# First graph stage on one core: one-hots, window sums and edge counts over 8 to 12 of a quad's 20 nodes, relation weights over 80 columns

## The chip, the core and the metric

The kernel runs on one core of a Trainium2 chip. The metric is the device time of one execution in microseconds (us). The core has the engines TensorE (PE, with its weight loads shown apart as PEld), VectorE (DVE), ScalarE (ACT), GpSimd (POOL) and SyncE (SP). They run side by side and meet at semaphores. The data are float32 but for the edge counts, which use bfloat16 one-hots.

## What is computed

A graph of 6250 nodes with 256 features has 206250 edges, sorted by destination, each with one of 8 relation types and a weight. Four layers follow each other: a graph layer, a mixture of experts, a graph attention layer, a second mixture of experts. The change touches the first graph layer only:

```python
def _L0_gnn_ref(h, weight, edge_src, edge_dst, edge_rel, edge_norm):
    N, in_feat = h.shape
    R = weight.shape[0]                                    # 8 relations
    msg = h[edge_src] * edge_norm[:, None]
    seg = edge_rel * N + edge_dst
    agg = jax.ops.segment_sum(msg, seg, num_segments=R * N)
    agg = agg.reshape(R, N, NUM_BASES, SUBMAT_IN)          # 8 blocks of 32
    W = weight.reshape(R, NUM_BASES, SUBMAT_IN, SUBMAT_OUT)
    out = jnp.einsum('rnbi,rbio->nbo', agg, W)
    return out.reshape(N, NUM_BASES * SUBMAT_OUT)

x = x + _L0_gnn_ref(_layernorm(x, axis=-1), L0_gnn_weight, src, dst, edge_type_8, edge_weight)
```

## The kernel before

The edges are cut into 1612 tiles of 128. Four tiles are a quad, sixteen a batch; there are 101 batches, and the first graph stage (`gnn0`) has one period for each. An edge's destination is at most 19 nodes behind the first destination of its quad, so a quad needs a window of NEAR = 20 nodes times 8 relations, which is CELLS = 160 columns.

For each tile POOL gathers the 128 source rows from HBM with one indirect DMA into `ring` (`gather`, L765). DVE makes a one-hot of 128 x 160, scaled with the edge weight (`one_hots`, L1020). PE multiplies the gathered rows, as the stationary operand of 128 columns, with that one-hot as the moving operand, in two halves of the features (`quad`, L922); a float32 matmul is two PE instructions, so a batch has 64 of them. DVE adds each quad's window from PSUM into `cells` at the quad's place in the batch (`add`, L1046). A batch's `cells` hold 148 nodes (P + NEAR) for each relation and half. In the next period PE multiplies the first 128 of these with the 8 relation weights (`weigh_one`, L905, 16 matmuls, 32 instructions), each placed behind an L922 matmul of the quads 2 and 3. The last one signals `done`. DVE then adds that window of 128 nodes to `acc` (`add_window`, L1038).

The order within a period is written out by hand for each engine. PE: the four quads, then the edge counts for the last graph stage (`count`, L960: 4 bfloat16 matmuls of up to 280 columns), and in some periods transposes (L943, L951). ACT: it waits for `done` of the batch before, casts the gather index of the batch three ahead (`stage_index`, L778), clears one `cells` buffer (L843) and does smaller copies. POOL: it waits for that index and issues the 16 gathers of a batch. DVE: `add` and the one-hots of two quads ahead for each quad, the pair one-hots for the counts (L1110), `add_window`, and once in four periods the layer norm of finished nodes (`norm`). The last three periods have no gathers to issue. Ahead of the stage, `edge_tables` makes the offsets and tests on DVE (`fits`) whether the edges keep to the windows; if not, a general path is run in place of the one described here.

A period is counted here from one cast of L778 to the next.

Of the kernel before, what the change touches and what calls it, by code (L numbers as in the profile page):

```python
# [31 lines left out]
P = 128  # L32
N = 6250
D = 256
# [41 lines left out]
CELLS = NEAR * RELS  # L76
CHUNK_X = 10
# [12 lines left out]
assert H * CELLS <= 512  # L90
assert BATCHES % 4 == 1
# [16 lines left out]
APART0, APART1 = P - NEAR, P - SLICE  # L108
# [73 lines left out]
def cols(start, n):  # L182
    return bass.ds(start, n)
# [69 lines left out]
def edge_tables(nc, k, g):  # L253
# [8 lines left out]
    with ExitStack() as ctx:  # L262
# [3 lines left out]
        def part_of(held, i):  # L266
# [12 lines left out]
                                    (("size", HEADS), ("bound", 1), ("fits", 10), ("flags", 3)))  # L279
# [6 lines left out]
        far_q, far_1 = a.sb("far_q", [P, 1]), a.sb("far_1", [P, 1])  # L286
# [150 lines left out]
        def _(dve):  # L437
            st = Steps(dve, s, 0, k)
            dve.memset(x[LAST_ROWS // 32 * 32:P, NODE_TILES - 1, :], 0.0).then_inc(cleared, 1)
            st.done(dve.memset(ones_c[:], 1.0))  # L440
            xs = Steps(dve, x_steps, 0, k)
# [90 lines left out]
            for q in range(QUADS):  # L532
# [3 lines left out]
            st.done(dve.tensor_scalar(k.base[:], apart_b[0:1, :, :].rearrange("p b q -> p (b q)"), 0.0, float(P),  # L536
                                      ALU.max, ALU.min))
            dve.wait_ge(taken_s, 4)
            st.then(dve.tensor_tensor(near, off_t[:], within, ALU.add))
            st.then(dve.tensor_reduce(far_q[:], near, AX, ALU.max))  # L540
# [3 lines left out]
            st.then(dve.scalar_tensor_tensor(far[:], far_q[:], float(P) / NEAR, far_1[:], ALU.mult, ALU.max))  # L544
# [12 lines left out]
            st.done(dve.tensor_reduce(fits[:, 5:6], due1[:], AX, ALU.min))  # L557
            st.done(dve.tensor_scalar(fits[:, 6:7], base_row[0:1, DENSE:DENSE + 1], float(FIX), None, ALU.is_ge))
# [122 lines left out]
def gnn0(nc, k, g):  # L681
# [5 lines left out]
    with ExitStack() as ctx:  # L687
        a = allocator(nc, ctx)
        ring, index = k.ring, k.index
        size = H * RELS * (P + NEAR)  # L690
        flat = [a.sb(f"cells{m}", [P, size])[:] for m in range(2)] + [k.spare[:, m * size:(m + 1) * size]
                                                                     for m in range(2)]
        cells = [v.rearrange("p (c n) -> p c n", n=P + NEAR) for v in flat]
# [19 lines left out]
        window_ps = banks[4][:, 0:H * P].rearrange("p (h n) -> p h n", h=H)  # L713
# [16 lines left out]
        def cells_of(m, *shape):  # L730
            n = int(np.prod(shape))
            if len(shape) == 1:
                return flat[m][:, 0:n]
            names = "abc"[:len(shape)]
            return flat[m][:, 0:n].rearrange(f"p ({' '.join(names)}) -> p {' '.join(names)}",
                                          **dict(zip(names[1:], shape[1:])))
        g_iota, g_hot, g_agg = cells_of(0, RELS * P), cells_of(1, RELS * P), cells_of(2, H, RELS, P)
        g_cols, g_rows = cells_of(3, 2 * H, P)[:, 0:H, :], cells_of(3, 2 * D)[:, D:2 * D]
# [3 lines left out]
        def share(p):  # L742

            return 2 * p * WIDTH, min(2, CHUNKS - 2 * p) * WIDTH

# [30 lines left out]
        def _(act):  # L776
# [48 lines left out]
            def period(b, m, n, j, p, mine, gathers, window, on_chip):  # L825
# [16 lines left out]
                if window:  # L842
                    act.copy(cells[(m - 1) % 4], zero[:].unsqueeze(2).broadcast_to([P, H * RELS, P + NEAR])  # L843
                             ).then_inc(cleared, 1)
# [53 lines left out]
        def _(pe):  # L898
# [4 lines left out]
            def weigh_one(m, i):  # L903
                h, r = i // RELS, i % RELS
                return pe.matmul(window_ps[:, h, :], k.wblk[:, h, r, :], cells[m][:, i, 0:P],  # L905
                                 start=(r == 0), stop=(r == RELS - 1))
# [6 lines left out]
            def quad(b, m, n, q, beside):  # L913
# [6 lines left out]
                for h in range(H):  # L920
                    for t in range(QUAD):
                        ins = pe.matmul(win[q][:, h, :], ring[:, m * BT + q * QUAD + t, h * P:(h + 1) * P],  # L922
                                        onehot[:, (q * QUAD + t) % HELD, :], start=(t == 0), stop=(t == QUAD - 1))
# [30 lines left out]
            def count(j, p):  # L954
# [4 lines left out]
                for t in range(QUAD):  # L959
                    ins = pe.matmul(banks[7][:, 0:n], low_hot[:, t, :], pair_hot[:, t, 0:n], start=(t == 0),  # L960
                                    stop=(t == QUAD - 1))
# [51 lines left out]
        def _(dve):  # L1013
            dve.memset(x[:], 0.0).then_inc(x_zeroed, 1)

            def one_hots(b, m, q):
                if q == 0:
                    dve.wait_ge(staged, b + 1)
                for t in range(q * QUAD, (q + 1) * QUAD):
                    ins = dve.tensor_scalar(onehot[:, t % HELD, :], k.cell[:], scal[m][:, OFF_KIND, t:t + 1],  # L1020
# [1782 lines left out]
```

## Time and profile before

| what | value |
|---|---|
| median of 3 runs | 5895.06 us (5890.69 to 5904.48) |
| profiled execution, its own time | 5908.03 us |
| its span, first to last instruction | 5906.3 us, mean granted clock 0.805 |
| PE busy | 4240.1 us, 72% |
| PE weight loads busy | 3423.1 us, 58% |
| POOL busy | 3090.9 us, 52% |
| DVE busy | 1857.5 us, 31% |
| ACT busy | 1109.4 us, 19% |
| L922, window sums | 6448 matmuls, mean 342 ns, 1428.9 us busy |
| L905, relation weights | 3232 matmuls in two groups, 404.3 and 417.1 us busy |

The page gives the busy time of each engine, the span in 40 slices, the DMA queues, the chain that ended last and the costliest groups. Matmuls are pipelined, so their durations overlap; what counts is the time from one start to the next. A clock of 1.00 is 2.4 GHz and one of 0.50 is 1.2 GHz. The first graph stage runs from about 100 to 2930 us. The first expert layer, the attention layer and the second expert layer follow it and aren't touched.

### The profile page before, as it was taken

How to read it: one execution, taken by the hardware profiler on the slowest of the kernel's cores; microseconds unless marked ns; L12 is line 12 of the kernel's file. 1: busy time of each engine (PE TensorE's matmuls, PEld its weight loads, DVE VectorE, ACT ScalarE, POOL GpSimd, SP SyncE). 2: the span in 40 equal slices, each digit the busy share in tenths (PEclk: the TensorE clock that was granted, in tenths of full speed). 3: DMA queues.
4: the chain of work that ended last, by engine and by line, in shares of the span. 5: the costliest groups of instructions: out<-in, count | busy, mean ns of one | idle time of the engine just before them, and what ended most of it. 6: DMA issues, size and time to landing. Idle time of an engine off the chain costs nothing. (4 is left out here: it accounts for less than half of the span.)

```text
span 5906.3 us, 69037 instructions
## 1 busy us (share of the span) xinstructions
PE 4240.1 (72%) x21342; PEld 3423.1 (58%) x21342; DVE 1857.5 (31%) x6511; ACT 1109.4 (19%) x2248; POOL 3090.9 (52%) x3233
## 2 busy tenths in 40 slices
PE   2666666666666666666699877877777777777778
PEld 1656555556556556655588754555555555555556
DVE  6333333333333333333366601212121212121212
ACT  2001100110110111110156401222222222222222
POOL 5555555555555555555222256656555555555652
PEclk7777777777777777777799887888888888888889
DMA  5222222222222222222221363333333333333331
GB/s 171 71 83 84 85 83 84 81 85 86 83 81 84 87 81 83 87 83 82 72 70 54 105 179 101 103 94 101 94 101 95 97 97 99 96 98 97 99 101 43
DMA packets 261449, 540.89 MB, mean 92 GB/s; under 512 B 59923, under 2 KB 135119, under 8 KB 261376
## 3 DMA queue, kind: packets, MB, share of 16 engines
q0 software_dynamic: 150672, 417.16, 24.9%
q10 hardware_dynamic: 70936, 75.36, 3.9%
q1 hardware_dynamic: 39768, 47.46, 2.6%
q8 instruction: 38, 0.62, 0.0%
q14 instruction: 35, 0.29, 0.0%
HBM read 480.63 MB, written 59.11 MB: 91 GB/s over the span
## 5 line engine op out<-in xcount | busy, mean ns | idle before, releaser
L765 POOL DMA_INDIRECT ring<-xn,index x1588 | 1504.0, 947 | 1277.9 <-ACT index L778 810.8
L1936 POOL DMA_INDIRECT ring<-table,index x1516 | 1452.6, 958 | 1005.1 <-ACT index L1952 571.4
L922 PE MATMUL bank<-spare,ring 128*128 128x160 f32 x6448 | 1428.9, 342 | 589.3 <-issue 529.2
L922 PEld LDWEIGHTS bank<-spare,ring 128*128 128x128 f32 x6448 | 1124.5, 222 | 687.1 <-issue 645.2
L2258 PE MATMUL bank<-ring,acc 128*32 128x264 f32 x3032 | 528.4, 487 | 475.3 <-issue 463.7
L2037 ACT ACTIVATE ework<-bank,bn 128x256 f32<-128x256 f32 x800 | 406.6, 560 | 1346.1 <-remote 813.1
L2258 PEld LDWEIGHTS bank<-ring,acc 128*32 128x32 f32 x3032 | 161.3, 123 | 782.8 <-issue 755.0
L905 PE MATMUL bank<-cells,wblk 128*128 128x128 f32 x1632 | 404.3, 322 | 238.7 <-issue 236.6
L905 PE MATMUL bank<-spare,wblk 128*128 128x128 f32 x1600 | 417.1, 342 | 160.0 <-issue 159.3
L1020 DVE TENSOR_SCALAR spare<-cell,scal 128x160 f32<-128x160 f32 x1612 | 496.8, 370 | 0.1
L778 ACT CAST index<-src_of 128x16 int32 (+1 forms) x100 | 20.4, 204 | 2514.2 <-PE bank L905 2410.2
L905 PEld LDWEIGHTS bank<-cells,wblk 128*128 128x128 f32 x1632 | 334.9, 231 | 266.8 <-issue 265.4
L2280 PE MATMUL bank<-acc,e_w 128*128 (+1 forms) x1600 | 465.2, 442 | 23.4 <-issue 15.4
L905 PEld LDWEIGHTS bank<-spare,wblk 128*128 128x128 f32 x1600 | 359.3, 253 | 180.2 <-issue 179.7
L2280 PEld LDWEIGHTS bank<-acc,e_w 128*128 128x128 f32 x1600 | 346.6, 223 | 146.1 <-issue 86.4
L2293 PE MATMUL bank<-ework,e_w 128*128 128x256 f32 x1600 | 398.0, 394 | 18.7 <-issue 12.0
L1046 DVE TENSOR_TENSOR cells<-cells,bank 128x320 f32 x203 | 99.1, 488 | 941.0 <-DMA ring<-in_edge_weight 730.7
L2305 PE MATMUL bank<-wo,ework 128*128 128x256 f32 x1600 | 382.1, 382 | 0.0
L2293 PEld LDWEIGHTS bank<-ework,e_w 128*128 128x128 f32 x1600 | 318.0, 199 | 72.6 <-issue 14.0
L1046 DVE TENSOR_TENSOR spare<-spare,bank 128x320 f32 x200 | 97.5, 488 | 827.6 <-DMA ring<-in_edge_weight 587.1
L2305 PEld LDWEIGHTS bank<-wo,ework 128*128 128x128 f32 x1600 | 305.9, 192 | 41.9
L2533 DVE SCALAR_TENSOR_TENSOR y<-bank,gate,y 128x256 f32 (+1 forms) x400 | 175.1, 479 | 436.2 <-PE bank L2305 171.8
(330 smaller groups left out, 3579.9 us busy)
## 6 DMA issues: line engine op xcount, KB each, us to landing
ring<-xn,index POOLq DMA_INDIRECT x1612
ring<-table,index POOLq DMA_INDIRECT x1516
sums<-acc ACTq DMA_DIRECT2D x101, 132.0 KB
counts<-panel ACTq DMA_DIRECT2D x72, 140.0 KB
table<-frow SPq DMA_DIRECT2D x24, 264.0 KB
nx<-in_x ACTq DMA_DIRECT2D x24, 256.0 KB
x<-nx ACTq DMA_DIRECT2D x24, 256.0 KB
fx<-x SPq DMA_DIRECT2D x24, 256.0 KB
```

The lines of the kernel that those rows point to most:

```text
L765: pool.indirect_dma_start(ring[:, m * BT + t, :], None, k.xn_d, bass.IndirectOffsetOnAxis(ap=index[m][:, t:t + 1], axis=0)).then_inc(got[m ...
L905: return pe.matmul(window_ps[:, h, :], k.wblk[:, h, r, :], cells[m][:, i, 0:P], start=(r == 0), stop=(r == RELS - 1))
L922: ins = pe.matmul(win[q][:, h, :], ring[:, m * BT + q * QUAD + t, h * P:(h + 1) * P], onehot[:, (q * QUAD + t) % HELD, :], start=(t == 0), ...
L1020: ins = dve.tensor_scalar(onehot[:, t % HELD, :], k.cell[:], scal[m][:, OFF_KIND, t:t + 1], scal[m][:, WEIGHT_KIND, t:t + 1], ALU.is_equal ...
L1046: dve.tensor_tensor(here, here, win[q].rearrange("p h (r n) -> p (h r) n", n=NEAR), ALU.add).then_inc(added, 1)
L1936: pool.indirect_dma_start(ring[:, par * BT + t, :], None, k.table1_d, bass.IndirectOffsetOnAxis(ap=index[par][:, t:t + 1], axis=0)).then_i ...
L2037: ins = act.activation(dst[:, e % 2, c, :], src[e % 2][:, c, :], ACT.Relu, scale=bn[:, i, q:q + 1], bias=bn[:, i + 1, q:q + 1])
L2258: ins = pe.matmul(win[q * SLICE:(q + 1) * SLICE, :], onehot[:, par * BT + t, :], ring[:, tile_at(par, t), :], start=(u == 0), stop=(u == Q ...
L2280: ins = pe.matmul(p1[e % 2][:, c, :], wa[:, e, h, c * P:(c + 1) * P], xt[:, cols(j % 2 * H + h, 1), :].rearrange("p a n -> p (a n)"), star ...
L2293: ins = pe.matmul(p2[e % 2][:, c, :], wb[:, e, h, c * P:(c + 1) * P], h1[:, e % 2, h, :], start=(h == 0), stop=(h == CH - 1))
L2305: ins = pe.matmul(py[e % 2][:, t * D:(t + 1) * D], h2[:, e % 2, h, t * P:(t + 1) * P], wo[:, e, h, :], start=(h == 0), stop=(h == CH - 1))
L2533: ins = dve.scalar_tensor_tensor(row, py[e % 2][:, t * D:(t + 1) * D], gate[:, cols(j % 2, 1), t, e:e + 1].rearrange("p a x -> p (a x)"), ...
```

## The change

Tile t of a quad now covers only its own part of the 20 nodes: 0 to 8, 2 to 12, 6 to 16 and 8 to 20. Its one-hot, its window sum and its edge counts are written over these nodes alone. In columns, L922 moves 64, 80, 80 and 96 in place of 160, and L960 moves 112, 140, 140 and 168 in place of 280. The batch's `cells` hold 80 nodes (WINDOW) in place of 148, so the relation weights move 80 columns in place of 128 and clearing takes 1280 elements in place of 2368. The number and order of PE's instructions stay as they are, and so do the 128 columns of weights that each matmul loads. `edge_tables` gets a few more instructions, which test that each tile keeps to its part; the arrays of the general path move to other addresses.

```diff
+PARTS = ((0, 8), (2, 12), (6, 16), (8, NEAR))
+WINDOW = 80
...
-APART0, APART1 = P - NEAR, P - SLICE
+APART0, APART1 = WINDOW - NEAR, P - SLICE
...
+            for u, (lo, hi) in enumerate(PARTS):
+                st.done(dve.memset(past_part[:, u:u + 1], float(NEAR - hi)))
+                st.done(dve.memset(from_part[:, u:u + 1], float(lo)))
...
+            real = within[0:1, 0:TILES].rearrange("p (q u) -> p u q", u=QUAD)
+            st.then(dve.tensor_reduce(least[:], real, AX, ALU.min))
             dve.wait_ge(taken_s, 4)
             st.then(dve.tensor_tensor(near, off_t[:], within, ALU.add))
-            st.then(dve.tensor_reduce(far_q[:], near, AX, ALU.max))
+            st.then(dve.tensor_reduce(far_q[:], near[:, 0:TILES].rearrange("p (q u) -> p u q", u=QUAD), AX, ALU.max))
+            st.then(dve.tensor_tensor(far_q[:], far_q[:], past_part[:], ALU.add))
+            st.then(dve.tensor_reduce(far[:], far_q[:], AX, ALU.max))
...
+            st.then(dve.tensor_tensor(least[:], least[:], from_part[:], ALU.is_ge))
+            st.done(dve.tensor_reduce(fits[:, 10:11], least[:], AX, ALU.min))
...
-        size = H * RELS * (P + NEAR)
+        size = H * RELS * WINDOW
...
+        def part_of(t, cells):
+            lo, hi = PARTS[t]
+            return cells.rearrange("p (r n) -> p r n", n=NEAR)[:, :, lo:hi]
+        def slots_of(t, cells):
+            lo, hi = PARTS[t]
+            return cells.rearrange("p (c n) -> p c n", n=WIDTH)[:, :, lo * CHUNK:hi * CHUNK]
...
-                    act.copy(cells[(m - 1) % 4], zero[:].unsqueeze(2).broadcast_to([P, H * RELS, P + NEAR])
+                    act.copy(cells[(m - 1) % 4], zero[:].unsqueeze(2).broadcast_to([P, H * RELS, WINDOW])
...
-                return pe.matmul(window_ps[:, h, :], k.wblk[:, h, r, :], cells[m][:, i, 0:P],
+                return pe.matmul(window_ps[:, h, :], k.wblk[:, h, r, :], cells[m][:, i, :],
...
-                        ins = pe.matmul(win[q][:, h, :], ring[:, m * BT + q * QUAD + t, h * P:(h + 1) * P],
-                                        onehot[:, (q * QUAD + t) % HELD, :], start=(t == 0), stop=(t == QUAD - 1))
+                        ins = pe.matmul(part_of(t, win[q][:, h, :]), ring[:, m * BT + q * QUAD + t, h * P:(h + 1) * P],
+                                        part_of(t, onehot[:, (q * QUAD + t) % HELD, :]), start=(t == 0),
+                                        stop=(t == QUAD - 1), skip_group_check=True)
...
-                    ins = pe.matmul(banks[7][:, 0:n], low_hot[:, t, :], pair_hot[:, t, 0:n], start=(t == 0),
-                                    stop=(t == QUAD - 1))
+                    ins = pe.matmul(slots_of(t, banks[7][:, 0:n]), low_hot[:, t, :], slots_of(t, pair_hot[:, t, 0:n]),
+                                    start=(t == 0), stop=(t == QUAD - 1), skip_group_check=True)
...
-                    ins = dve.tensor_scalar(onehot[:, t % HELD, :], k.cell[:], scal[m][:, OFF_KIND, t:t + 1],
-                                            scal[m][:, WEIGHT_KIND, t:t + 1], ALU.is_equal, ALU.mult)
+                    ins = dve.tensor_scalar(part_of(t % QUAD, onehot[:, t % HELD, :]), part_of(t % QUAD, k.cell[:]),
+                                            scal[m][:, OFF_KIND, t:t + 1], scal[m][:, WEIGHT_KIND, t:t + 1],
+                                            ALU.is_equal, ALU.mult)
...
-                here = k.acc[:, :, cols(base[0] + AHEAD0, P)]
+                here = k.acc[:, :, cols(base[0] + AHEAD0, WINDOW)]
...
+                        lo, hi = (CHUNK * n for n in PARTS[t])
+                        ins = dve.tensor_scalar(pair_hot[:, t, i * WIDTH + lo:i * WIDTH + hi], k.cell[:, lo:hi],
```

## Rows read from the trace of the kernel before

**Rows 1.** The page: the granted TensorE clock in tenths, 40 slices.
```profile
PEclk7777777777777777777799887888888888888889
```

**Rows 2.** Windows: us, busy of PE, PEld, DVE, ACT, POOL; PEclk, DMA, GB/s.
```profile
444.70:2863.10 2418.40, 1580.39 (x8773) 1435.94 (x8772) 856.79 (x3087) 255.59 (x454) 1302.82 (x1376) 0.76 0.28 84
```

**Rows 3.** The line L778 in the stage: one cast in each period.
```profile
L778 ACT CAST index<-src_of x87: 203/204/205, 444.7 to 2863.1; 128x16 int32 x86, 128x16 int32<-128x16 f32 x1
```

**Rows 4.** Windows of one period (columns as in rows 2).
```profile
1738.30:1746.70 8.40, 8.40 (x67) 8.29 (x65) 3.60 (x12) 3.14 (x5) 5.67 (x6) 1.00 0.30 87
1746.70:1761.20 14.50, 4.69 (x15) 3.12 (x14) 3.23 (x15) 0.00 (x0) 9.45 (x10) 0.64 0.34 99
1761.20:1764.50 3.30, 2.70 (x12) 2.88 (x13) 1.58 (x5) 0.00 (x0) 0.00 (x0) 0.50 0.00 0
1764.50:1766.40 1.90, 1.90 (x17) 1.85 (x17) 0.26 (x1) 0.04 (x1) 0.00 (x0) 1.00 0.00 0
```

**Rows 5.** Timeline of that period: start us, us, engine, line, operation, count [idle before].
```profile
1739.28 0.94 POOL L765 DMA_INDIRECT ring<-xn,index  x1 [8.73 <-ACT index L778]
...
1743.16 0.44 PE L922 MATMUL bank<-spare,ring 128*128 128x160 f32 x2
...
1743.66 0.44 PE L922 MATMUL bank<-spare,ring 128*128 128x160 f32 x2
...
1749.21 0.19 PEld L905 LDWEIGHTS bank<-cells,wblk 128*128 128x128 f32 x1 [0.55 <-issue]
...
1753.42 0.29 PEld L905 LDWEIGHTS bank<-cells,wblk 128*128 128x128 f32 x1 [1.11 <-issue]
1754.12 0.37 PE L905 MATMUL bank<-cells,wblk 128*128 128x128 f32 x1 [0.98 <-issue]
...
1758.02 0.95 POOL L765 DMA_INDIRECT ring<-xn,index  x1 [0.30 <-issue]
...
1762.71 0.74 PE L922 MATMUL bank<-spare,ring 128*128 128x160 f32 x2
...
1763.67 0.74 PE L922 MATMUL bank<-spare,ring 128*128 128x160 f32 x2
```

**Rows 6.** Windows: two periods to their last gather; the second's first 2.0 us.
```profile
1625.60:1647.50 21.90, 13.42 (x80) 11.29 (x77) 7.13 (x26) 3.15 (x5) 15.12 (x16) 0.79 0.35 98
1400.20:1402.20 2.00, 2.00 (x9) 1.57 (x7) 2.00 (x8) 2.00 (x2) 0.94 (x1) 0.50 0.12 36
1400.20:1422.10 21.90, 12.95 (x77) 11.43 (x74) 7.81 (x28) 3.15 (x5) 15.12 (x16) 0.73 0.34 99
```

**Rows 7.** Windows: a tail at the lower clock, and a short period.
```profile
1874.60:1880.70 6.10, 5.97 (x25) 5.84 (x26) 1.98 (x6) 0.00 (x0) 0.00 (x0) 0.51 0.00 0
1178.90:1203.50 24.60, 16.04 (x108) 14.28 (x106) 8.70 (x32) 3.24 (x5) 15.14 (x16) 0.82 0.30 88
```

**Rows 8.** Timeline: matmuls of 8 moving columns with 128 columns of weights.
```profile
3675.81 0.95 PE L2323 MATMUL bank<-wr,acc 128*128 128x8 f32 x8
```

**Rows 9.** Windows: the stage's start and end, when no gathers run.
```profile
159.90:176.40 16.50, 16.50 (x113) 16.50 (x114) 7.82 (x26) 0.00 (x0) 0.00 (x0) 0.89 0.00 1
2894.50:2912.00 17.50, 17.43 (x130) 17.39 (x131) 8.28 (x31) 3.50 (x3) 0.00 (x0) 0.91 0.08 27
```

**Rows 10.** Windows: the wait in a period in which DVE normalises.
```profile
1658.00:1663.20 5.20, 0.14 (x2) 0.00 (x0) 3.85 (x16) 0.00 (x0) 3.79 (x4) 0.90 0.34 102
```

**Rows 11.** Groups by line and form in the stage: count, busy us, mean ns.
```profile
L1020 DVE TENSOR_SCALAR spare<-cell,scal 128x160 f32<-128x160 f32 x1376 | 424.6, 371 | 0.0
```

**Rows 12.** Timeline ahead of the stage: DVE, POOL and PE.
```profile
68.35 1.89 DVE L540 TENSOR_REDUCE far_q<-spare 128x1 f32<-128x1664 f32 x1
...
92.30 0.26 DVE L590 COPY offs<-off_t 128x112 f32<-128x112 f32 x1
...
96.00 0.95 POOL L355 DMA_INDIRECT ring<-xn,index  x1 [0.30 <-issue]
...
159.90 0.64 PE L922 MATMUL bank<-spare,ring 128*128 128x160 f32 x1 [19.76 <-DVE spare L1020]
```

## What the change does to the time, predicted before it ran

> **What bounds the kernel now.** The granted clock in the page's slices is about 0.7 through the first graph stage and 0.8 to 1.0 behind it [rows 1]. So the stage is read by itself. L778 casts an index once in each period; 87 casts from 444.7 to 2863.1 us are 86 periods in 2418.4 us, 28.1 us each [rows 2, 3]. PE starts 8773 matmuls in them, 102 for each, and is busy in 65% of the stretch, POOL in 54%, DVE in 35% [rows 2]. No engine is full, so a period has to be opened in order of time.
>
> The period at 1738.2 us has three parts [rows 4]. For 8.4 us PE streams, 67 matmuls at 2.4 GHz. For 14.5 us it trickles, 15 matmuls with gaps that the timeline puts down to issue, to nothing it can name; single instructions stand 0.7 us or a multiple of it apart [rows 5]. For the last 5.2 us it streams again, 12 matmuls at 1.2 GHz and 17 at 2.4 GHz. The trickle goes with the gathers: POOL's sixteen run from 1739.28 to 1758.02 us [rows 5], and PE is back at its stream 3 us behind the last one. Where no gathers run, at the stage's start and end, PE streams without a break, 113 matmuls in 16.5 us and 130 in 17.5 us [rows 9]. What starves PE meanwhile the profile doesn't show, and I don't need to know: about 80 matmuls get through by the end of the gathers [rows 6], the rest is a tail, and `done` at its end releases L778 and with it the next sixteen gathers. The loop is the gathers (23.1 us to the end of the trickle) plus the tail.
>
> So a matmul that is made cheaper in the first stream only reaches the trickle sooner. It counts in the tail, and in the two stretches without gathers.
>
> **What one matmul costs after the change.** Now, in the stream at 2.4 GHz, two L922 and two L905 take 0.50 us (1743.16 to 1743.66), and 0.96 us at 1.2 GHz (1762.71 to 1763.67) [rows 5]. That fits 160 and 128 columns, each passed at two cycles: 0.133 and 0.107 us at 2.4 GHz. By columns alone, 80 would cost half as much as 160. But each matmul still loads 128 columns of float32 weights, and L2323 shows what that is worth: eight matmuls of 8 moving columns take 0.95 us, 0.12 us each [rows 8], as long as L905 takes for 128. Moving columns fall to 64, 80, 80 and 96, and none of these reaches 128; between the 0.12 of this row and the 0.107 of 128 columns I take 0.112 us for every L922 and L905 at 2.4 GHz, so L905 gains nothing. At 1.2 GHz a weight load's record grows from 0.19 to 0.29 us, and the matmul starts 0.70 us behind the load in the trickle but 0.21 us behind it in a stream [rows 5]; the growth of 0.10 is what 256 cycles differ by between the two clocks. I take 0.213 us. The four take 0.45 and 0.85 us in place of 0.50 and 0.96: a tenth, not a half.
>
> **Which clock the tail gets.** This is not in the trace of before and decides the sign. The clock falls in the trickle and comes back behind a stream [rows 4]. In one period PE streamed 25 matmuls for 6.1 us at 1.2 GHz before it came back [rows 7]. In those streams columns move without a break. In the new stream at 1.2 GHz 80 columns move for 0.133 us of each 0.213 us, five eighths, and the array waits for weights in the rest. No row of this stage has the clock rise behind such a thin stream. I take the end at which it doesn't rise in the stage; the other end is a rival below. The Trainium skill says of the same clock (TensorE: Matmul & The Clock Gate, What's actually happening) that "the default state is throttled, and activity releases the throttle"; the trace agrees in that the clock falls in the trickle. It is a rule that speaks against this change, which takes out activity and leaves the time of the loads.
>
> **The sum, at 1.2 GHz throughout.** Twelve of the 86 periods are short (24.6 to 27.5 us, one of them in [rows 7] with 108 matmuls and hardly a tail). The other 74 last (2418.4 - 12 x 25.5) / 74 = 28.5 us, a tail of 28.5 - 23.1 = 5.4 us. In it 24 matmuls are left: 102 less about 78.
>
> First, these 24 at 0.213 us are 5.1 us: -0.3. Second, the head of the period is slow too. Of two periods of one kind, the one that began at 2.4 GHz had 80 matmuls by the last gather, the one that began with 9 in 2.0 us at 1.2 GHz had 77 [rows 6]. Three more in the tail are +0.6 us. An ordinary period becomes 28.8 us, +0.35. The stage has 97 periods with gathers, of which 83 are ordinary: +29 us. The short ones have no tail: 0.
>
> Third, the start without gathers: 113 at 0.213 us are 24.1 us in place of 16.5, +7.6. Fourth, the end: 130 at 0.213 us are 27.7 in place of 17.5, +10.2 [rows 9]. Together +47 us.
>
> The bounds of this sum: with no loss at the head, -0.3 x 83 + 18 = -7 us; with six fewer matmuls in place of three, (-0.3 + 1.3) x 83 + 18 = +101 us.
>
> **What lies beside other work.** The one-hots take 64 to 96 columns in place of 160. L1020 has 371 ns each [rows 11], and one can't save more than half of that, 0.7 us for a quad; DVE is on the path only in the period of the norm, where PE sits idle for 5.2 us [rows 10], and that period falls into the trickle afterwards like the others, which takes the gain. The same holds for the count matmuls, which stand at the head, for ACT's shorter clearing and for DVE's shorter `add_window`. Were the trickle not there, all these would be worth 1 to 2 us in a period. The shorter memsets of `cells` lie ahead of an idle time of 19.76 us before PE's matmul at 159.90 us, which the gathers set, not DVE [rows 12]. What `edge_tables` adds costs at most 1.9 us for the reduction of `least` (the longer one beside it has 1.89) and four small steps of 0.2: 2.7 us. DVE is done at 92.56 us and POOL's last early gather at 96.95 [rows 12]: 4.4 us of cover, cost 0, and up to 2.7 us if the cover fails. The inputs keep to the parts: the tiles of a quad reach offsets of 5, 9, 13 and 18 nodes against ends of 8, 12, 16 and 20, and begin at 0, 3, 6 and 10 against 0, 2, 6 and 8, all worked out from the reference's edges.
>
> **Rivals.** First, not slower: the clock comes back in the tail as it does now. Then some 3.4 us at 1.2 GHz [rows 4] pass 16 matmuls in place of 14, and the 8 left at 0.112 us take 0.9 us, where 10 at 0.125 took 1.25: -0.35 us for 83 periods is -29 us, and a tenth of the 34 us at start and end makes -33: 5862. It decides at the tail, by whether PEclk is 0.5 or 1.0 there. For it: the tail streams, with no gap between the engine's records. Against it: the idle array.
>
> Second, faster by much: the load of weights doesn't bind at 1.2 GHz, only columns do. The 24 of the tail then cost 0.133 us, 3.2 us in place of 5.4: -2.2 x 83 = -183 us, and some 12 at the ends: 5700. The Trainium skill (the same page, LDWEIGHTS) has a load take its columns by 1.2, 107 ns for 128, and names no clock; the trace agrees at 2.4 GHz with 112 ns and contradicts it at 1.2 GHz, where the record is 0.10 us longer.
>
> Third, no change: the clock stays low, but the trickle lets through what the head lost, which is the lower bound above, -7 us: 5888.
>
> Fourth, the run-time test sends the kernel to the general path. Its 1612 tiles take 8 matmul instructions of 512 columns, 0.43 us each at 2.4 GHz by columns: 5.5 ms more. The offsets above speak against it.
>
> **The numbers.** The sum is against the profiled execution's own 5908.0 us, of which the span is 5906.3. The median of the runs, 5895.1, lies 13 us lower, and a difference carries over: 5895 + 50 = 5945 us. The chances: the forecast 0.54, the first rival 0.22, the second 0.05, the third 0.14, the fourth 0.01, and 0.04 for something slower that I don't see. The range from 5850 to 6010 takes in the forecast with both its bounds (5888 and 5996), the first rival and the third. Alone, the forecast's range is 5890 to 6000. A measurement of this kernel can tell about 0.2%, 12 us, from no change. Faster by more than that: the first rival but for 0.02, the second, 0.02 of the third, 0.27. Within it: 0.02, 0.10 and 0.06 of the forecast's lower part, 0.18. Slower: 0.55.
>
> **What would show each step.** Starts of L922 and L905 in a stream: 0.11 us at 2.4 GHz and 0.21 at 1.2 GHz; at 0.07 or 0.13 the weights don't bind. PEclk: 5 in the slices of the stage in place of 7; if it still reads 7, the first rival. The period: 28.8 us in place of 28.5, the trickle still ending 23 us behind the cast, with some 75 matmuls by then. The start and end without gathers: 24 and 28 us. I am wrong altogether if the trickle changes with the matmuls' length, say if PE gets through 85 and more by the end of the gathers, since the tail is all that I cost.

## The result, and the profile after

The kernel after has a median of 5940.4 us (9 runs, 5930.5 to 5959.0), beside 5900.6 us for the kernel before (10 runs, 5890.7 to 5907.3). The ratio is 1.0072, with a 95% interval of 1.0059 to 1.0084: slower, by 40 us. The profiled execution of after took 5943.8 us, its span 5942.1, 35.8 more than the span before.

The page of the kernel after: the busy time of the engines, the granted clock in 40 slices, and the groups that answer to L922 and L1020 (the lines have moved: L942 is the window sum, L925 the relation weights, L1041 the one-hots, L785 the gather, L798 the cast).

```profile
PE 4545.0 (76%) x21342; PEld 3828.8 (64%) x21342; DVE 1727.8 (29%) x6524; ACT 1030.0 (17%) x2248; POOL 3103.3 (52%) x3233
...
PEclk7555555555555555555599887888888888888889
...
L942 PE MATMUL bank<-spare,ring 128*128 128x80 f32 (+2 forms) x6448 | 1630.1, 397 | 416.8 <-issue 340.7
...
L1041 DVE TENSOR_SCALAR spare<-cell,scal 128x64 f32<-128x64 f32 (+1 forms) x1612 | 410.7, 328 | 0.1
```

PE moves half the columns in its window sums and is busy for 305 us more than before. The slices of the stage read 5 where they read 7 [rows 1]. The work behind the stage has the same digits as before.

Windows of the kernel after (us; busy of PE, PEld, DVE, ACT, POOL; PEclk, DMA, GB/s): the stage's start; the 86 periods; a period behind the norm, the only kind in which the clock still rises, before the rise and after it; an ordinary period's head, trickle and tail; a stretch at the stage's end in two pieces.

```profile
157.30:178.10 20.80, 20.71 (x97) 20.71 (x98) 5.80 (x22) 0.00 (x0) 0.00 (x0) 0.50 0.00 0
447.20:2897.10 2449.90, 1804.95 (x8774) 1758.36 (x8772) 742.12 (x3087) 185.57 (x453) 1307.16 (x1376) 0.54 0.28 83
1702.00:1704.00 2.00, 2.00 (x13) 2.00 (x11) 1.25 (x6) 1.40 (x3) 0.94 (x1) 0.50 0.40 149
1704.00:1714.30 10.30, 7.53 (x62) 7.22 (x62) 3.76 (x15) 0.47 (x2) 7.60 (x9) 1.00 0.37 112
1758.80:1773.40 14.60, 14.60 (x71) 14.60 (x70) 5.62 (x25) 2.33 (x5) 10.47 (x11) 0.50 0.31 95
1773.40:1781.70 8.30, 2.86 (x10) 2.27 (x10) 0.00 (x0) 0.00 (x0) 4.74 (x5) 0.50 0.32 95
1781.70:1787.50 5.80, 5.14 (x27) 5.38 (x28) 1.84 (x7) 0.02 (x1) 0.00 (x0) 0.50 0.00 0
2929.00:2943.20 14.20, 14.11 (x68) 14.14 (x69) 4.64 (x22) 0.16 (x1) 0.00 (x0) 0.50 0.00 1
2943.20:2952.00 8.80, 8.80 (x68) 8.80 (x66) 2.62 (x11) 2.73 (x4) 0.00 (x0) 0.81 0.17 61
```

The stage: as many matmuls and gathers as before, 31.5 us more [rows 2], 28.49 us for a period in place of 28.12, a clock of 0.54 in place of 0.76. The period that begins at 1758.8 us has the three parts of [rows 4], but it streams for 14.6 us where that one took 8.4, and the trickle begins behind about as many matmuls (71 here, 67 in [rows 4]). PE then gets 10 matmuls in 8.3 us and does the last 27 in 5.8 us. DVE and ACT are busy for 115 and 70 us less than in [rows 2].

The clock rises in one period of four, the one behind the norm (19 of the 86), here from 1704.0 to 1714.3 us. The others stay at 0.50 from end to end.

Timeline of the kernel after, PE alone: starts in a stream at 2.4 GHz, and in one at 1.2 GHz.

```profile
1707.43 0.40 PE L925 MATMUL bank<-spare,wblk 128*128 128x80 f32 x2
...
1709.22 0.40 PE L925 MATMUL bank<-spare,wblk 128*128 128x80 f32 x2
...
2916.89 0.66 PE L925 MATMUL bank<-cells,wblk 128*128 128x80 f32 x2
...
2918.62 0.64 PE L925 MATMUL bank<-cells,wblk 128*128 128x80 f32 x2
```

The first two rows stand 16 matmuls apart, 1.79 us, 0.112 us each. The other two stand 8 matmuls apart, 1.73 us, 0.216 us each. The columns of the sums fell by half, but the time from start to start only from 0.125 to 0.112 us and from 0.240 to 0.216 us. What each of these matmuls has as before is its load of 128 columns of weights.

**Where the 35.8 us of the span are.** The cast that ends the start comes 1.7 us later than before, the periods up to the first of the 86 add 0.8, the 86 add 31.5, the end of the stage adds 5.0 (51.9 us from the last of these casts to the last window sum before, 56.9 after), and the rest of the program takes 3.2 us less.

### The profile page after: what moved, and what is told of

It reads as the page before. It is cut to its first block and busy times, and to the rows that moved or that the text cites. A ratio compares the mean times of both kernels' runs of the same rounds, so it can differ in the third digit from the quotient of the medians.

```text
span 5942.1 us, 69051 instructions
## 1 busy us (share of the span) xinstructions
PE 4545.0 (76%) x21342; PEld 3828.8 (64%) x21342; DVE 1727.8 (29%) x6524; ACT 1030.0 (17%) x2248; POOL 3103.3 (52%) x3233
## 5 line engine op out<-in xcount | busy, mean ns | idle before, releaser
L785 POOL DMA_INDIRECT ring<-xn,index x1588 | 1508.6, 950 | 1310.1 <-ACT index L798 842.5
L942 PE MATMUL bank<-spare,ring 128*128 128x80 f32 (+2 forms) x6448 | 1630.1, 397 | 416.8 <-issue 340.7
L942 PEld LDWEIGHTS bank<-spare,ring 128*128 128x128 f32 x6448 | 1476.5, 311 | 449.3 <-issue 371.0
L925 PE MATMUL bank<-cells,wblk 128*128 128x80 f32 x1632 | 513.9, 410 | 147.3 <-issue 145.1
L925 PE MATMUL bank<-spare,wblk 128*128 128x80 f32 x1600 | 464.3, 379 | 184.7 <-issue 183.8
L925 PEld LDWEIGHTS bank<-cells,wblk 128*128 128x128 f32 x1632 | 443.1, 325 | 157.5 <-issue 156.0
L925 PEld LDWEIGHTS bank<-spare,wblk 128*128 128x128 f32 x1600 | 393.8, 294 | 192.3 <-issue 191.8
L2303 PE MATMUL bank<-acc,e_w 128*128 (+1 forms) x1600 | 482.7, 454 | 26.2 <-issue 18.0
L798 ACT CAST index<-src_of 128x16 int32 (+1 forms) x100 | 20.4, 204 | 2585.9 <-PE bank L925 2552.4
L1041 DVE TENSOR_SCALAR spare<-cell,scal 128x64 f32<-128x64 f32 (+1 forms) x1612 | 410.7, 328 | 0.1
```

What stands on the lines that cost most here:

```text
L785: pool.indirect_dma_start(ring[:, m * BT + t, :], None, k.xn_d, bass.IndirectOffsetOnAxis(ap=index[m][:, t:t + 1], axis=0)).then_inc(got[m ...
L942: ins = pe.matmul(part_of(t, win[q][:, h, :]), ring[:, m * BT + q * QUAD + t, h * P:(h + 1) * P], part_of(t, onehot[:, (q * QUAD + t) % HE ...
L1041: ins = dve.tensor_scalar(part_of(t % QUAD, onehot[:, t % HELD, :]), part_of(t % QUAD, k.cell[:]), scal[m][:, OFF_KIND, t:t + 1], scal[m][ ...
L2303: ins = pe.matmul(p1[e % 2][:, c, :], wa[:, e, h, c * P:(c + 1) * P], xt[:, cols(j % 2 * H + h, 1), :].rearrange("p a n -> p (a n)"), star ...
```

## Experiments

Ratios are to the kernel before as it was measured beside each run, with 95% intervals. The period is the mean of 86, from the first gather of the 15th batch to that of the 101st and last; before it is 28.12 us, after 28.49. Where matmuls left for a tail are counted, the count is of PE's starts in the trace from 2.9 us behind the issue of a batch's last gather to the next cast, over these 86. It takes in what PE starts in the 0.4 to 0.7 us between the last relation weight and the cast: the four count matmuls, and at times the first of the next batch.

### Only PE's moving columns made wider again: 128

```
+MOVE = ((0, 16), (0, 16), (4, NEAR), (4, NEAR))
+WCOLS = 128
-        ... pe.matmul(window_ps[:, h, :], k.wblk[:, h, r, :], cells[m][:, i, :], ...)
+        ... pe.matmul(window_ps[:, h, :], k.wblk[:, h, r, :], flat[m][:, i * WINDOW:i * WINDOW + WCOLS], ...)
-        ... pe.matmul(part_of(t, win[q][:, h, :]), ..., part_of(t, onehot[...]), ...)
+        ... pe.matmul(moved_of(t, win[q][:, h, :]), ..., moved_of(t, onehot[...]), ...)
```

> The changed kernel with wider matmuls and nothing else wider: PE moves 128 columns in each window sum (16 nodes of the quad's 20, the cells beside a tile's part are zeros that are set once ahead of the stage) and 128 in each relation-weight matmul (the 48 beyond the batch's 80 nodes are not read). One-hots, DVE's adds and ACT's clearing are those of the changed kernel. PE has more columns to move, and the same instructions and weight loads. My theory (the load of 128 weight columns sets the time of each of these matmuls, and the changed kernel is slow because TensorE's clock stays at 1.2 GHz while the array idles): two and two matmuls take 0.43 us at 2.4 GHz and 0.85 at 1.2 GHz, the granted clock of the stage reads 7 again in place of 5, and the time is 5900 for the kernel before, less 0.35 us in 83 periods, less some 8 us at the stage's start and end: about 5863 us, 77 us below the changed kernel. Rival 1, the loss comes with the sums over parts (their cells lie with gaps in PSUM and in the one-hots) or with another wait, not with the clock: about 5940 us as the changed kernel. Rival 2, moving columns set the time: four take 0.43 us at 2.4 GHz where the changed kernel takes 0.27 to 0.32, and this one is slower than the changed kernel.

Measured: 0.9878 (0.9863 to 0.9892). Against the changed kernel's 1.0072 this is 1.9% faster, with 60% more columns in PE's stream and nothing taken away. The slices of its page:

```profile
PEclk7777777777677777777899888888888888888889
```

And its windows, of the stage and of one period in two pieces:

```profile
435.20:2802.60 2367.40, 1442.80 (x8772) 1312.83 (x8772) 744.71 (x3087) 185.84 (x454) 1302.03 (x1376) 0.72 0.29 86
1645.20:1657.60 12.40, 9.64 (x77) 8.52 (x74) 5.16 (x21) 1.87 (x4) 8.54 (x10) 1.00 0.38 117
1657.60:1672.20 14.60, 7.25 (x31) 6.67 (x31) 1.86 (x7) 0.01 (x1) 6.58 (x7) 0.50 0.25 72
```

The clock reads 7 again, DVE, ACT and POOL are busy as in the changed kernel (742, 186, 1307 us), PE 362 us less. So the changed kernel's loss goes with the clock, and rival 2 of this run falls. Rival 1, the gaps of the sums over parts, falls with sums_only below, which has the same parts. The clock is paid for in the head: the tails run at 1.2 GHz in both, for 90% of their time here and for all of it in the changed kernel, and at 0.21 to 0.22 us a matmul, but 22.4 matmuls are left for them here (4.70 us) and 25.5 there (5.60 us).

The gain over the kernel before is twice what I worked out: the period is 27.53 us, 0.59 less and not 0.35. I had let the clock come back in the tail after 3.4 us. The third window holds a whole tail, at 0.50: here the clock came back only in the next head. The kernel before has 22.5 matmuls left in 5.29 us, and its tails too are at 1.2 GHz for 86% of their time. At that clock 128 columns save more on a matmul (0.240 to 0.213 us) than at 2.4, and 22 times 0.027 us are the 0.59.

### One half of the change at a time, and DVE's and ACT's part alone

```
dve_only:     MOVE = ((0, NEAR),) * QUAD, WCOLS = 128   (PE's columns as before, but for the 4 count matmuls)
weights_only: PARTS = ((0, NEAR),) * QUAD, WINDOW = 80
sums_only:    PARTS as in the change, WINDOW = 128
```

> The changed kernel with PE's columns as before (160 and 128); the one-hots, DVE's adds of the window and ACT's clearing are the short ones of the change. My theory: all these lie beside other work, but for the memsets ahead of the stage, where the changed kernel's trace shows the first long stream end 6 us earlier than I had worked out: 5895 us, within 0.2 per cent of the kernel before, clock 7. Rival: DVE's and ACT's savings of 1 to 2 us in a period reach the end of the period: 5710 to 5810 us, and then the changed kernel hides a gain behind a larger loss.

> Only the 80 columns of the relation weights, with what goes with them (clearing, cells, the added window); one-hots, window sums and counts over all 20 nodes and 160 columns. My theory: two and two matmuls take 0.49 us at 2.4 GHz and 0.96 at 1.2 GHz, where the kernel before has 0.50 and 0.96; two thirds of the matmuls still move 160 columns, so the clock comes back as before: 5890 to 5900 us, clock 7. Rival, it is the relation weights that keep the clock down (they stand in the tail, where it used to come back): 5930 to 5960 us, clock 5 or 6.

> Only the parts: one-hots, window sums and counts over 8 to 12 nodes, and 128 columns of cells and relation weights. My theory: by time per matmul it is as the changed kernel (0.45 us for four at 2.4 GHz, 0.85 at 1.2 GHz); two thirds of the matmuls idle the array. If the clock comes back in the tail it is about 5870 us, if it doesn't 5940; I take 5925, with a clock that comes back in some periods (6 in the slices). Rival, the loss comes with the relation weights of 80 columns: 5870 us, clock 7.

The slices of dve_only, weights_only and sums_only:

```profile
PEclk7777777777777777777799887888888888888889
```
```profile
PEclk6777777777777777777799887888888888888889
```
```profile
PEclk6666766767666676666799888888888888888889
```

dve_only: 0.9977 (0.9966 to 0.9987), 13 us faster, where I expected 5 and the rival 90 to 190. The period is 28.02 us, 0.10 less; 112 us of DVE's and 70 of ACT's busy time are worth 9 us in the stage, and the start ends 3.6 us earlier. So they do lie beside other work, nearly.

weights_only: 1.0026 (1.0016 to 1.0035), 15 us slower, where I expected no more than the time before. The clock reads 7, as I said, but 6 at the very start, and the period is 28.31 us. Both theories miss: it isn't that the relation weights of the tail hold the clock down as in the changed kernel (the stage's mean is 0.73), yet they cost more than the nothing that I gave them. By what they do so stays open. The trace is of the fastest of twelve executions, 31 us under their median, so 28.31 us is if anything too short.

sums_only: 0.9950 (0.9937 to 0.9963), 30 us faster. The clock comes back in part, as I said, but with 27.84 us a period it is already faster than before; I had 5925 us and it was about 5871 on that scale. That is the rival's time (5870), but not its clock (6 in most slices and not 7), and the relation weights alone cost 15 us and not the changed kernel's 40. The two halves don't add up: +15 and -30 us alone, +42 together. Of the two, neither alone leaves the clock at 1.2 GHz; together they do.

### Between 80 and 128 columns

```
cols112: MOVE = ((0, 14), (0, 14), (4, 18), (6, NEAR)), WCOLS = 112
cols96:  MOVE = ((0, 12), (1, 13), (5, 17), (8, NEAR)), WCOLS = 96
```

> As the run with 128 columns, but 112 in the window sums (14 nodes) and 112 in the relation weights. Instructions, weight loads and DVE's and ACT's work are the same in this kernel, the one with 128 and the changed one; only moving columns differ. My theory: a matmul takes no less time than with 128 (0.11 and 0.21 us), the array idles a little more, and the clock comes back as with 128 or a little later: as the kernel with 128 columns, 1.0 to 1.2 per cent under the kernel before (5830 to 5845 if that has 5900), clock 7. Rival, moving columns set the time down to some size: 0.38 us for four at 2.4 GHz in place of 0.43, and 0.3 us less in each tail: 2 per cent under the kernel before.

> As the run with 128 columns, but 96 in each of the two kinds of matmul: as many columns in the mean as the run with parts alone (64 to 96 in the sums, 128 in the relation weights), where the slices read 6 and 7. My theory: it lies between the run with 128 columns and the changed kernel, since the clock comes back in some periods only: 5870 to 5900 us for a kernel before of 5900, clock 6. Rival, the clock has nothing to do with it and the loss sits in the gaps of the sums over parts (12 nodes lie with gaps of 8 here): 5940 us as the changed kernel, or, if only the changed kernel's unlike parts do it, 5830 as with 128.

The stages of cols112 and of cols96 in windows:

```profile
441.70:2822.00 2380.30, 1457.88 (x8769) 1343.62 (x8768) 746.35 (x3086) 185.87 (x454) 1303.07 (x1376) 0.71 0.29 85
```
```profile
438.10:2841.90 2403.80, 1485.59 (x8771) 1399.45 (x8771) 744.56 (x3087) 185.96 (x454) 1302.40 (x1377) 0.69 0.29 84
```

| columns, sums / weights | ratio | period, us | mean clock in the stage |
|---|---|---|---|
| 160 / 128 (dve_only) | 0.9977 | 28.02 | 0.75 |
| 128 / 128 | 0.9878 | 27.53 | 0.72 |
| 112 / 112 | 0.9919 (0.9901 to 0.9937) | 27.68 | 0.71 |
| 96 / 96 | 0.9945 (0.9928 to 0.9962) | 27.95 | 0.69 |
| 64 to 96 / 80 (the change) | 1.0072 | 28.49 | 0.54 |

All five have the same instructions, weight loads, one-hots, adds and clearing; only columns differ. Of these five the time is lowest at 128 moving columns, as many as there are weight columns to load. 160 columns cost time; fewer than 128 save none, and each step has a lower mean clock. cols112 was meant to be as good as 128 and is 0.4% behind, so the price is paid in steps and not at one edge. cols96 is 5868 us for a kernel before of 5900, at the edge of the 5870 to 5900 that I expected. The rivals of these two runs had 2% under the kernel before for cols112, and 5940 or 5830 us for cols96; neither came. The mean clock alone doesn't order the times: with 160 columns it is highest, because PE then works longer at it.

### Fewer instructions

```
-                                 start=(r == 0), stop=(r == RELS - 1))
+                                 start=(r == 0), stop=(r == RELS // 2 - 1))
-                        if beside and q >= BESIDE:
-                            ins = weigh_one((m - 1) % 4, ((q - BESIDE) * H + h) * QUAD + t)
+                        if beside and q - BESIDE == h:
+                            ins = weigh_one((m - 1) % 4, h * RELS + t)
```

> The changed kernel without half of the relation weights: relations 4 to 7 are left out of the product, so 8 of a period's 16 such matmuls and 16 of its 104 instructions are gone (one group behind the window sums of quad 2, one behind those of quad 3, so that the last instruction of a period stays the last). My theory, a period is the gathers and then whatever matmuls are left, at 0.213 us: 16 fewer are 3.4 us, 283 us in 83 periods and some 10 at the start and end: about 5650 us, the trickle still ending 23 us behind the cast. Rival 1, the end of a period is set by something beside PE (DVE's adds, the norm, the clearing): less than 1 us in a period, 5850 us or more. Rival 2, the trickle gives PE a share of time and not a number of instructions, so that fewer matmuls also mean fewer by its end: 1 to 2 us in a period, 5770 to 5860 us.

Measured: 0.9602 (0.9582 to 0.9622), 4.7% under the changed kernel, 277 us where I expected 290.

```profile
PEclk7555555555555555555999888888788888888889
```
```profile
422.90:2637.50 2214.60, 1522.18 (x7396) 1471.87 (x7395) 741.32 (x3085) 185.96 (x454) 1304.07 (x1376) 0.54 0.31 92
```

The period is 25.75 us, 2.74 less. By the count, 25.5 matmuls were left for the tail in the changed kernel and 11.8 here: 13.7 of the 16 come off the tail, which shrinks from 5.60 to 2.90 us. So in most periods neither DVE nor ACT sets the end (rival 1), and the trickle gave PE nearly the number of instructions that it gave before, not a share of time (rival 2).

It isn't so in all. In 13 of these 86 periods the last relation weight starts 1.1 to 13.0 us before the cast, and the cast stands 3.9 to 4.3 us behind the issue of the last gather; before there are 4 such periods. What the cast waits for there no run shows. It is a floor under the tail: the 4 periods before last 24.5 or 24.6 us.

### The gathers no longer wait for the last matmul

```
+                if gathers and not (isinstance(b, int) and b + 4 >= BATCHES):
+                    for q in range(QUADS):
+                        act.wait_ge(got[m * QUADS + q], 16 * QUAD * (n + 1))
+                    stage_index(b + 4, m)
                 ...
                 if window:
                     act.wait_ge(done, b)
-                if gathers and later:
-                    stage_index(b + 3, (m + 3) % 4)
                 ...
-                stage_index(2, 2)
+                for m in range(FIRST_STAGED, 4):
+                    stage_index(m, m)
```

> The run with 128 columns, and ACT casts the gather index of the batch four ahead at the start of its period, when that batch's slot of the index has been read, in place of the index three ahead behind the last relation weights. So POOL's gathers go out as soon as each quad's place in the ring is free, and no longer wait for the end of the period. My theory of the period (gathers, then the matmuls that are left, since the gathers wait for the last matmul): the sum falls apart, and the period becomes the longer of POOL's sixteen gathers (16 times 1.26 us, 20.1) and PE's own way through its 104 instructions. If the trickle holds only while the gathers of a period pile up, 22 to 25 us: 5250 to 5550 us. If it holds whenever gathers run at all, PE gets 1 to 4 instructions per us all the time and the period grows to 28 us or far more: 5850 us and up. I take the first, with less trust than in anything else here: 5500 us. Rival, gathers aren't released by the last matmul at all: no change, 1.2 per cent under the kernel before.

Measured: 0.9360 (0.9338 to 0.9383), 5536 us where I took 5500 and trusted it least. The gathers of cols128 and of this kernel in the groups of the stage:

```profile
L792 POOL DMA_INDIRECT ring<-xn,index x1588 | 1502.9, 946 | 1219.1 <-ACT index L805 751.9 <-issue 460.0 <-ACTq L919 5.3
```
```profile
L792 POOL DMA_INDIRECT ring<-xn,index x1588 | 1502.7, 946 | 884.4 <-issue 432.0 <-DMA ring<-in_edge_weight 350.8 <-PE bank L952 84.0
```

752 us in which POOL waited for the index are gone; 435 us in which it waits for places in the ring (PE's sums, or a DMA by the records) have come. A period is 24.07 us, 3.5 less, for 20.1 us of gathers. This is the direct test of the step that `done` releases the gathers, and it gives more than any choice of columns did.

> The kernel before (160 and 128 columns, all of its DVE and ACT work) with the earlier cast of the gather index alone. The same edit on the run with 128 columns took 5.2 per cent of the kernel before off it. My theory, the wait of the gathers for the last matmul is what the edit takes away, and it is the same one here: 0.50 us for four matmuls in place of 0.43, some 75 of them now not hidden in a gather's time: up to 1.9 us more in a period than release_128, 180 us at most; 5.0 to 3.5 per cent under the kernel before, 5650 us. Rival, the edit only pays with short one-hots and adds on DVE: less than 2 per cent under the kernel before.

> The changed kernel with the earlier cast of the gather index. My theory: PE now runs more of its matmuls while it alone is waited for, so that its clock costs more than before: at 1.2 GHz throughout 104 instructions at 0.213 us are 22.2 us, beside gathers of 20.1, where release_128 has 24.1 us in a period with both clocks. So release_after is slower than release_128 by more than the 1.9 per cent that the pair without the edit differs by: 3 to 5 per cent, 5700 to 5800 us, clock 5. Rival, with the wait for the last matmul gone PE's pace matters less: the same 1.9 per cent or none, 5536 to 5640 us.

> The run with 128 columns, but each gather in the stage fetches 512 bytes for a row in place of 1024 (half-rows, of other nodes than asked for), and both feature halves of the window sums are taken from them. POOL issues as many gathers of as many rows, PE has the same instructions. It asks what starves PE in the middle of a period, which the profile puts down to nothing. Theory 1, the bytes that land in SBUF or the DMA engines' time: the trickle lets through far more, the stage's period falls from 27.5 to 24 us or less (20.1 us of gathers and a short tail), some 5500 us. Theory 2, POOL's issuing or the number of rows: no change, 27.5 us, as the run with 128 columns. I take theory 2, at 0.6.

Beside these three kernels the kernel before took 6033 us, 2% more than beside the others, though the chip on record is the same (number 11); why isn't known, and only ratios are compared. release_before: 0.9307 (0.9290 to 0.9323), better than I expected. release_after: 0.9341 (0.9323 to 0.9359). Their stages, in that order:

```profile
398.60:2489.90 2091.30, 1477.34 (x8801) 1382.82 (x8802) 857.50 (x3111) 263.11 (x449) 1307.87 (x1376) 0.82 0.33 97
```
```profile
397.90:2491.30 2093.40, 1813.93 (x8772) 1780.78 (x8770) 758.11 (x3110) 195.69 (x449) 1305.96 (x1376) 0.53 0.33 97
```

One runs at a mean clock of 0.82, the other at 0.53, and the stages differ by 0.1%. The rival holds and my expectation (3 to 5% over release_128) falls: with the gathers free, many columns at a high clock and few at a low one take the same time, PE busy for 71% or for 87% of it. In release_after there is little left before PE itself would set the period.

half_rows: 0.989 (0.986 to 0.992), as cols128 with 0.988, though half the bytes landed (0.17 and 47 GB/s for 0.29 and 86):

```profile
440.50:2863.40 2422.90, 1430.59 (x8772) 1312.07 (x8772) 744.39 (x3087) 185.92 (x454) 1300.24 (x1377) 0.72 0.17 47
```

By 2.9 us behind the last gather's issue PE has started 76.7 matmuls, no more than the 79.6 of cols128. So the bytes of the gathers aren't what starves PE in the trickle. Whether it is POOL's issuing, or the number of rows, stays open: no run changed these.

> release_128 once more. In the last call the kernel before had 6033 us, in the one with release_128 5919, so the three kernels with the earlier cast can only be compared by their ratios (0.936 with 128 columns, 0.931 with 160 and 128, 0.934 with the changed columns). My theory after those runs: with the gathers free of the last matmul, a period is set by the gathers and by what they leave to PE, PE's pace at either clock counts for little, and the ratio itself depends on the chip. On a chip where the kernel before has about 5919 us I expect 0.936 again, on one where it has 6033 a ratio of 0.925 to 0.935. Rival, the ratio of release_128 is 0.936 on every chip, and 128 columns are no better than 160 once the gathers are free.

Measured: 0.9346 (0.9330 to 0.9362), with the kernel before at 5915.9 us: 5524.8 us. 128 columns give 0.935 and 0.936 on two chips (14 and 11), each with a kernel before of some 5917 us, and the three kernels with the earlier cast lie within 0.6% of each other. With the gathers free, 128 columns are no better than 160 (0.931, beside the kernel before of 6033 us). Whether the ratio depends on the chip stays open: 128 columns weren't measured beside that one.

## Why the prediction was right, and where it wasn't

The forecast was 5945 us, slower; it is 5940. Some of that closeness is luck: the terms for the start and the end were too high by 11 us together, and the forecast adds 50 us to 5895 where its sum is 47; the terms say nothing of the other 3. Step by step:

**The loop as gathers and tail.** Right, and shown from both sides. Sixteen instructions out of a period take 2.74 us off it (fewer), and the gathers freed from `done` take off 3.5 (release_128).

**The cost of a matmul.** Right: 0.112 and 0.216 us against 0.112 and 0.213. The 112 ns that the prediction has of the trace at 2.4 GHz was its own choice between 0.107 and 0.12; the trace after is the one that shows it. Its "0.21 us behind the load in a stream" stands in no line of [rows 5]. The second rival, that columns alone count at 1.2 GHz, is refuted by these starts: 80 columns would have given 0.133. (Its price was off as well: 113 and 130 matmuls at 0.133 us are 2 us less than the start's 16.5 and the end's 17.5, not 12.) The times of the kernels with 128, 112 and 96 columns say the same.

**The clock.** Right in what it sets: 5 in the slices. That it was the cause is shown by cols128 for the columns and by sums_only for the gaps of the parts. I had it stay low in all periods; in one of four, the one behind the norm, it rises in the head for some 10 us. The head then reaches the trickle sooner, and these periods are 0.05 us longer than before in the mean, where the other three kinds are 0.16, 0.49 and 0.80 us longer.

**The tail.** I had 24 matmuls left before and 27 after, a tail from 5.4 to 5.7 us, an ordinary period longer by 0.35. The traces have 22.5 and 25.5 left over all periods, 3.0 more, and tails of 5.29 and 5.60 us: 3.0 at 0.216 us are +0.65, and 22.5 at 0.220 in place of 0.235 are -0.34. By the issue of the last gather PE has started 77.1 and 74.0. So both terms came as they were added up. The third rival, that the trickle lets through all that the head lost, has no fewer; six fewer, my upper bound, is what the trickle's pace of one matmul a us gives for a head that reaches it 6.2 us later than in [rows 4]. The trickle lets through half of that.

**The short periods.** I gave these nothing, and the others 29 us in all 97. Measured are 32.3 in all 97 (31.5 and 0.8). Of the 31.5 us the twelve shortest periods have 9 (25.3 us in the mean before, 26.1 after), and the other 74 have 22, 0.30 us each (28.57 and 28.87). So the nothing was wrong, and the 0.35 a little high.

**Start and end.** These terms were mis-sized: +7.6 and +10.2 us forecast, +1.7 and +5.0 measured. At the start I let 113 matmuls follow PE's wait, as in [rows 9], and wrote that the shorter memsets lie under cover of the gathers [rows 12]. In the trace after 97 follow, 16 had been done before. dve_only, with the same short memsets and PE's columns as before, reaches the cast at the end of the start 3.6 us earlier than the kernel before. The gathers ahead of that stream end earlier too, their last issues in before and in dve_only:

```profile
150.94 0.95 POOL L765 DMA_INDIRECT ring<-xn,index  x1 [0.30 <-issue]
```
```profile
149.08 0.95 POOL L792 DMA_INDIRECT ring<-xn,index  x1 [0.30 <-issue]
```

That is 1.9 of the 3.6 us. Whether the memsets brought the gathers forward, and what the other 1.7 us are, no run shows; that they cost nothing and save nothing isn't borne out. At the end the clock does come back, in the second of the two windows above: 68 matmuls in 8.8 us behind 68 in 14.2. I had priced all of the end at 1.2 GHz.

**DVE and ACT.** I wrote 0; dve_only shows 13 us. In the changed kernel it is masked by the rest.

**The first rival's price.** Had the clock come back, I had 5862 us. cols128, where it comes back for the heads, gives 0.9878 times the time before, 5828. The step that fails is that the tail would still end at 2.4 GHz as in [rows 4]: it runs at 1.2 for 90% of its time, where the gain for each matmul is larger. The period of [rows 4], with 1.9 of 5.2 us at 2.4 GHz, is not a typical one before either (14%).

So the sum of 47 us stands against 35.8 in the two profiled executions: 3.3 missed in the periods, 5.9 too much at the start, 5.2 too much at the end, and 3.2 that the later stages took less without being touched. The medians differ by 40.

## What to carry to other kernels

Cut a matmul's moving columns down to what the load of its weights takes, and no further: here 128 for 128 float32 weight columns; with 64 to 96 a matmul took no less at either clock (0.112 and 0.216 us) and the clock fell. Fill them with zeros or unread neighbours if there is nothing else to move. Ask first what the period waits for: moving one cast of 0.2 us ahead of a wait gave 6.9% on the kernel before, the best choice of columns 1.2%.

## What was not expected of the hardware

The trickle begins, in most periods, at a place in PE's order and not at a time. But for the period of the norm, where it begins behind 32 matmuls, it begins behind 62 to 72 in 53 of 62 periods before and in 52 of 62 after (medians 66 and 70), 8.9 us into the period before and 14.7 after in the median. Three of the four quads are 64 matmuls. Where they are 56 (fewer), it begins behind exactly 56 in 16 of 56 such periods. (Its begin is taken as a gap of over 0.6 us with the five from there over 0.5 us in the mean.) It isn't the loading of code: between 480 and 2830 us the DMA records of the kernel before have no packet of the queues that load it. It doesn't depend on the bytes gathered (half_rows), and when the gathers run nearly without a pause (release_128, POOL issuing in 63% of the stage) PE still gets its 102 matmuls in 24.07 us.

PE's busy share and its granted clock go apart: PE's records cover 74% of the changed kernel's stage at a clock of 0.54, and 61% of cols128's at 0.72. The Trainium skill says (TensorE: Matmul & The Clock Gate, What's actually happening) that activity releases the throttle; here the larger busy share went with the lower clock.
